# Writing the mask of three transposed scores into PSUM with VectorE, and moving the second norm's transposes two scores later

**Profile.** One profiled execution on the slowest core, in us unless ns is written; L12 is line 12 of the kernel. 1 busy time (PEld: TensorE's weight loads), 2 busy tenths in 40 slices (PEclk: granted clock), 3 DMA queues, 4 the chain that ended last, 5 costly groups with the idle time before them and its releaser, 6 DMA issues.

```text
span 114.6 us, 2414 instructions
## 1 busy us (share of the span) xinstructions
PE 107.6 (94%) x836; PEld 88.4 (77%) x836; DVE 74.9 (65%) x260; ACT 74.1 (65%) x157; POOL 29.1 (25%) x42
## 2 busy tenths in 40 slices
PE   5867999799999999999999999999999999999991
PEld 2434757467666667767799999999899999999991
DVE  5887799884376793258959577959966455662231
ACT  1437999575799588586897576556446565655630
POOL 5438970373041240040235047202000000000000
PEclk9999999976999999999999999999999999999999
DMA  2888893500500230600000000000000100000001
GB/s 45 230 285 215 176 373 137 170 21 23 163 3 0 84 108 0 181 5 6 0 0 0 0 6 3 0 0 0 6 0 3 46 6 0 0 0 0 0 6 46
DMA packets 8953, 6.71 MB, mean 59 GB/s; under 512 B 1046, under 2 KB 7374, under 8 KB 8942
## 3 DMA queue, kind: packets, MB, share of 16 engines
q1 hardware_dynamic: 7838, 5.96, 16.6%
q0 software_dynamic: 160, 0.14, 1.7%
q10 hardware_dynamic: 944, 0.46, 1.4%
HBM read 6.20 MB, written 0.26 MB: 56 GB/s over the span
## 4 chain that ended last, share of the span: by engine, by line
PE 83%; DVE 6%; DMA 3%; ACT 2%; issue 1%; SPq 1%; POOL 1%; DVEq 0%; ACTq 0%
PE bank L582 23%; PE bank L568 8%; PE bank L440 7%; PE bank L570 7%; PE bank L569 7%; PE bank L477 6%; PE bank L480 6%; PE bank L495 6%; DMA cols<-in_L_gnn_E_dram 3%; DVE junk L909 3%; PE bank L419 2%; PE bank L709 2%; PE bank L552 1%; PE bank L380 1%; PE bank L395 1%
## 5 line engine op out<-in xcount | busy, mean ns | idle before, releaser
L817 ACT ACTIVATE PT<-bank,cols 128x256 f32<-128x256 f32 x64 | 30.1, 476 | 19.0 <-PE bank L570 19.0
L582 PE MATMUL bank<-w_sb,PT 128*128 128x128 f32 x240 | 36.5, 275 | 0.0
L582 PEld LDWEIGHTS bank<-w_sb,PT 128*128 128x128 f32 x240 | 31.8, 191 | 0.0
L909 DVE CUSTOM_DVE_ANT_0 junk<-bank,maskb 128x512 bf16<-128x512 f32 x32 | 21.7, 690 | 7.0 <-PE bank L440 6.9
L568 PE MATMUL bank<-xe_part,w_part 128*128 128x256 f32 x64 | 23.3, 364 | 0.0
L768 ACT ACTIVATE PT<-bank 128x512 f32<-128x512 f32 x32 | 18.1, 595 | 4.5 <-PE bank L480 4.0
L1028 DVE SCALAR_TENSOR_TENSOR acc<-bank,wexp,acc 128x128 f32<-128x128 f32 x32 | 9.8, 345 | 14.8 <-PE bank L582 14.0
L480 PE MATMUL bank<-QA,KA 66*128 66x256 f32 x64 | 19.0, 390 | 0.0
L570 PE MATMUL bank<-xe_part,w_part 128*128 128x256 f32 x64 | 18.0, 282 | 0.0
L569 PE MATMUL bank<-xe_part,w_part 128*128 128x256 f32 x64 | 18.0, 282 | 0.0
L322 POOL TENSOR_TENSOR w_part<-w_sb,w_part 128x512 fp32r<-128x512 f32 x8 | 10.3, 1293 | 21.8 <-ACT w_part L776 21.8
(11 more groups left out here) (139 smaller groups left out, 135.4 us busy)
## 6 DMA issues: line engine op xcount, KB each, us to landing
w_sb<-in_L_ffn_W_dram SPq DMA_DIRECT2D x16, 256.0 KB, 5.1
adj_sb<-in_adj_dram SPq DMA_DIRECT2D x2, 512.0 KB, 5.6
hn_sb<-in_L_gnn_h_neigh_dram ACTq DMA_DIRECT2D x1, 256.0 KB, 3.9
x_sb<-in_x_dram SPq DMA_DIRECT2D x1, 128.0 KB, 3.1
x_sb<-in_x_dram ACTq DMA_DIRECT2D x1, 128.0 KB, 4.0
out_dram<-acc SPq DMA_DIRECT2D x1, 128.0 KB, 1.8
out_dram<-acc SPq DMA_DIRECT2D x2, 64.0 KB, 1.5
bv_bc<-in_L_gnn_bv_dram POOLq DMA_DIRECT2D x1, 64.0 KB, 4.1
```

Source lines behind the costliest of these rows:

```text
L582: last = pe.matmul(bank[S_BANK[m % 2]][:, t * P:(t + 1) * P], hid[:, n % NH_RING, t * P:(t + 1) * P], w2_sb[:, e, c, :], start=(c == 0 and ...
L817: act.activation(hid[:, n % NH_RING, :], bank[X_BANK[(NU * NX_U + n) % len(X_BANK)]][:, 0:TOK], ACT.Gelu, bias=cols[:, C_B1 + n % HALF_E:C ...
L909: dve.tensor_tensor_reduce(out=junk[:, n % 2, :], in0=bank[S_BANK[n % 2]][:], in1=maskb[:, unit[u][0] * HT + t, :], scale=1.0, scalar=-3e3 ...
```

**Starting point.**

- time, median of 3 runs: 116.31 us (115.42 to 116.66)
- the profiled execution's own time: 116.45 us
- its span: 114.6 us
- TensorE matmuls busy: 107.6 us (94%)
- DVE busy: 74.9 us (65%)
- ScalarE busy: 74.1 us (65%)
- mask matmuls (L477), 32 of 128x512: 12.9 us, mean 403 ns
- chain that ended last: TensorE 83%, DVE 6%, DMA 3%
- granted TensorE clock, mean: 0.985

**Computes.**

```python
# attention (x is first normalised; k and v come from h_neigh + E[edge_types])
scores = einsum('bhd,bnhd->bhn', q, k) / sqrt(DH)            # 512 x 8 x 512, DH = 16
mask = adjacency[:, None, :] == 0
attn = softmax(where(mask, -1e9, scores)); attn = where(mask, 0, attn)
x = x + einsum('bhn,bnhd->bhd', attn, v).reshape(512, 128) @ Wo.T + bo
# experts, on the normalised x
top_p, top_idx = top_k(softmax(xt @ Wr + br), 2); weights = top_p / top_p.sum()
xn = layernorm(xt)
h = gelu((xn * ln_g[e] + ln_b[e]) @ W1[e] + b1[e])           # 128 -> 512
y = h @ W2[e] + b2[e]                                        # 512 -> 128
x = x + sum over the two chosen experts of weights * y
```

**Patch.** Three of the transposed scores, numbers 22, 23 and 24, lose their mask matmul. DVE copies the mask from SBUF (bf16) into their bank (f32) instead, right after the second normalisation of the attention output, once the exponential has left the bank; TensorE waits for the copy and adds both scores to what lies there. Apart from this the transposes of the second norm go from after score 26 to after score 28, the router's matmuls from after score 28 to after score 30, and ScalarE's copy of the transposes from after exponential 26 to after exponential 28.

```diff
+        SEEDED = (22, 23, 24)
@@ transposed_scores(n), TensorE
                 b = bank[X_BANK[n % len(X_BANK)]]
-                pe.matmul(b[:], identb[:], maskT[:, 2 * ip:2 * ip + 2, half * TOK:(half + 1) * TOK], start=True, stop=False)
+                if n in SEEDED:
+                    pe.wait_ge(seeded, SEEDED.index(n) + 1)
+                else:
+                    pe.matmul(b[:], identb[:], maskT[:, 2 * ip:2 * ip + 2, half * TOK:(half + 1) * TOK], start=True, stop=False)
                 for k in range(2):
                     i = 2 * ip + k
                     last = pe.matmul(b[:, k * TOK:(k + 1) * TOK], KA[:, head, i * P:(i + 1) * P],
-                                     QA[:, head, half * TOK:(half + 1) * TOK], start=False, stop=(k == 1))
+                                     QA[:, head, half * TOK:(half + 1) * TOK], start=False, stop=(k == 1),
+                                     skip_group_check=n in SEEDED)
@@ main loop, TensorE
-                if n == 26:
+                if n == 28:
                     transpose_xn2(0)
-                if n == 28:
+                if n == 30:
                     route(0)
@@ DVE
+            def seed_masks(n):
+                u, r = n // NX_U, n % NX_U
+                half, ip = unit[u][0], r // G
+                dve.wait_ge(maskT_ready, half + 1)
+                dve.wait_ge(exp_done, n - len(X_BANK) + 1)
+                dve.tensor_copy(bank[X_BANK[n % len(X_BANK)]][:].rearrange("p (i t) -> p i t", i=2),
+                                maskT[:, 2 * ip:2 * ip + 2, half * TOK:(half + 1) * TOK]).then_inc(seeded, 1)
...
             normalise(1)
+            seed_masks(22)
+            seed_masks(23)
+            seed_masks(24)
             second_norms(0)
```

More of the change, by code:

```diff
@@ L191, in gnn_ffn_kernel @@
         nmax_in_first = sem("nmax_in_first")
+        seeded = sem("seeded")
         st_done, exp_done, pv_done, o_ready = sem("st_done"), sem("exp_done"), sem("pv_done"), sem("o_ready")
@@ L213, in gnn_ffn_kernel @@
         pick_at = {2: H, 4: H + 1, 6: H + 2, 8: H + 3}
+        SEEDED = (22, 23, 24)
+        SEED_AFTER_MAXIMUM = {}
         MAXIMA_BANK = [MISC] * NU + [S_BANK[0]]
@@ L1046, in _ @@
                     normalise(0)
+                if n in SEED_AFTER_MAXIMUM:
+                    seed_masks(SEED_AFTER_MAXIMUM[n])
             normalise(1)
+            seed_masks(22)
+            seed_masks(23)
+            seed_masks(24)
             second_norms(0)
```

**Forecast.** TensorE was taken to set the pace: 0.8 us of masks and a 0.2 us wait removed, less 0.2 to 0.3 us of new wait, gave 0.75 us gained, so 115.55 us, range 114.9 to 116.5 us.

**Outcome.** Slower: a run takes 0.72% more time than it did.

| | before | after |
|---|---|---|
| time, median of 20 runs | 115.75 us | 116.38 us |
| ratio, 95% interval | | 1.0072 (1.0043 to 1.0102) |
| span of the profiled execution | 114.6 us | 114.6 us |
| DVE busy | 74.9 us | 77.8 us |
| mask matmuls | 32, 12.9 us | 29, 11.2 us |

The kernel became 0.7% slower, within 1% of before, but against the forecast direction and beyond its interval. Of the changed kernel's 18 runs without the two slow ones, 14 had a granted clock of 1.00 and a median of 116.30 us, and 4 had 0.985 and 117.60 us; measured beside the first experiments, the kernel before took 115.45 us in 19 runs at 1.00 and 116.53 us in 5 at 0.985.

What follows compares the result with a forecast made beforehand.

Steps and rivals of the forecast that it cites:

- The three mask matmuls are worth 0.8 us.: TensorE, attention's second half: removing three mask matmuls saves 0.32 us behind the weighted values and 0.23 us for each other.
- No copy is waited for, and the norm's work isn't pushed back.: DVE after the attention output's normalisation: three 0.6 us copies end near 47.3 us, before norm work can start near 47.6 us.
- The norm ends 0.3 us earlier, and moving its transposes takes a wait of 0.2 us off TensorE.: Second norm: projection and norm end 0.3 us earlier; transposes two scores later remove TensorE's wait of some 0.2 us.
- forecast was 1.0: Start of the hidden layer on TensorE: about 1.0 us earlier.
- DVE's expert inputs come perhaps 0.2 us later.: ScalarE copies transposes behind two more exponentials; expert inputs, router and DVE's second normalisation come no earlier, perhaps 0.2 us later.
- TensorE will wait 0.2 to 0.3 us at the last output transposes, and behind that it is the only limit.: Last attention output's transposes: TensorE arrives near 58.8 us, normalisation ends 58.9 us; 0.2 to 0.3 us new wait, 0.75 us gain remains.

Runs made afterwards that it cites:

- the first experiments: Changed kernel with GpSimd held off the last four W1 rests until DVE's third normalisation: 115.24 us; with the fifth expert's subtraction cut in four: 115.83 us.

**Why the prediction was wrong.**

The forecast was 115.55 us, 0.75 us faster than the 116.31 us then known; measured were 116.38 us against 115.75 us, a ratio of 1.0072 (1.0043 to 1.0102). The main cause is a collision of two engines that the forecast did not look for. In the changed kernel DVE's addition of the two router weights (128x16) started 0.07 us after a 1.27 us GpSimd subtraction on W1, was shut out until that ended, and took 1.23 us instead of 0.17 us. The normalisation behind it came 1.06 us later, and TensorE stood idle 1.41 us for it. With one wait that makes GpSimd start later, and everything of the change kept, the addition took 0.17 us, the idle time 0.34 us, and the kernel 115.24 us, a ratio to the kernel before of 0.9944 (0.9905 to 0.9983).

Point by point, with distances from the second transposes of the attention output, a mark ahead of the change:

- **"The three mask matmuls are worth 0.8 us." Too large.** Score 26 comes 5.52 us behind the mark instead of 6.05: 0.53 us. The first of the three was counted at 0.32 us, as it stood in the chain of waits behind the weighted values. It gave only 0.13: 0.32 + 0.24 us for mask and scores became 0.43 us for the scores alone. So 0.19 us of the 0.32 stayed when the mask matmul went, and passed to the scores that came next. The other two gave some 0.23 us each, and about 0.05 us was lost again ahead of the next weighted values.
- **"No copy is waited for, and the norm's work isn't pushed back." Right.** The three copies took 1.87 us together, 0.62 each, and ended at 46.54 us, ahead of the projection's result at 47.17. With the copies alone, and the transposes in their old place, the kernel took 115.44 us, ratio 0.9953 (0.9910 to 0.9996).
- **"The norm ends 0.3 us earlier, and moving its transposes takes a wait of 0.2 us off TensorE." Half right.** The projection started 0.13 us earlier, 2.98 us behind the mark instead of 3.11, since only the first mask lies ahead of it. Moving the transposes was worth 0.29 us (0.82 - 0.53), and as much with the move alone. So the hidden layer began 0.82 us earlier; forecast was 1.0.
- **"DVE's expert inputs come perhaps 0.2 us later." Too small.** They came 0.43 us later (8.17 us behind the mark instead of 7.74), as the transposes themselves started 0.18 us later (6.93 us behind the mark instead of 6.75), and ScalarE, busy with exponentials, copied them 0.70 us after their start instead of 0.47.
- **"TensorE will wait 0.2 to 0.3 us at the last output transposes, and behind that it is the only limit." This is the step that failed.** The place was right and the size was not. TensorE arrived 0.84 us earlier and started 0.73 us later, so its weight load waited 1.57 us. Of these, 0.5 us are what the earlier TensorE and the later DVE make (0.84 + 0.43, less 0.77 of slack that was there before); with GpSimd held off, 0.5 us was measured, where 0.2 to 0.3 was forecast. The other 1.06 us are the collision. The forecast followed DVE and TensorE, and left GpSimd out. GpSimd's subtraction is released by ScalarE behind the third gelu, that is, by TensorE's progress. So it moved 0.83 us forward, while DVE's addition moved 0.43 us back. Before, the addition began 1.19 us ahead of GpSimd; the change took 1.26 us of that and they met.

That the collision is the cause, and not the later transposes, was tried both ways. With the move alone, and all masks by TensorE, the addition came 0.06 us after GpSimd, took 1.24 us, and the kernel 117.38 us (ratio 1.0117, 1.0032 to 1.0203). The same with GpSimd held off took 115.91 us (ratio 0.9997, 0.9950 to 1.0043), and the stretch from the mark to the router weights' transposes fell by 1.07 us. With that wait alone added to the kernel before, the stretch stayed at 17.40 us.

Without the collision the change gains 0.29 us up to those transposes (17.11 us against 17.40), not the 0.75 us of the forecast. Neither half brings this alone: the copies alone gain 0.13 us, as TensorE then waits 0.48 us for the norm, and the move alone, with GpSimd held off, loses 0.22 us.

How long the lockout lasts was shown by cutting the subtraction in four. GpSimd was then busy for 1.70 us, 0.43 us a piece, DVE's addition took 0.42 us, and the kernel 115.83 us (ratio 0.9991, 0.9946 to 1.0035). The Trainium skill, "SBUF — State Buffer", Who interferes with whom, states: "A DVE instruction with two SBUF inputs contends with a GpSimd instruction that reads SBUF". Of the port pair that the two share it says there: "Issue order, not op shape, decides who blocks." The trace agrees: the addition reads two SBUF tensors, was issued second and ended 0.03 us after GpSimd, while beside the same kind of GpSimd instruction in the kernel before (59.20 to 60.48 us) DVE's maximum of the denominators, which reads one tensor from PSUM, took its usual 0.17 us.

What stays open: the kernel before with only the added wait on GpSimd gave a ratio of 0.9967 (0.9931 to 1.0003), though its trace shows no gain from the mark on. The clock does not explain it, as at a granted clock of 1.00 it took 115.26 us against 115.68 us. TensorE reached the mark at 42.93 us in that trace, and between 43.15 and 43.54 us in those of the changed kernel and its five variants, though no edit acts ahead of the mark. Why it varies was not found. The gain of 0.29 us is therefore taken from the trace and not from a ratio; the runs at a granted clock of 1.00 put it at 0.25 us (115.20 us against 115.45 us).

**What to carry to other kernels.**

When a change makes one engine earlier and another later, follow every third engine that either of them releases, and look for pairs of DVE and GpSimd instructions whose order they reverse: a DVE instruction of 0.17 us with two SBUF inputs can cost as much as the GpSimd instruction that it meets. Put GpSimd's long work behind a wait that places it in a gap of DVE, or cut it into shorter instructions. And count a matmul that follows another tile shape by what its neighbours cost, since part of its cost can stay when it goes, as 0.19 of 0.32 us did here.

**What the runs showed of the hardware.**

- A DVE addition of two SBUF tensors that began 0.06 or 0.07 us after a 1.27 us GpSimd subtraction took 1.24 or 1.23 us instead of 0.17 us; against a piece of 0.43 us it took 0.42 us.
- In all eight kernels the last step of the fourth expert input, also with two SBUF inputs, met GpSimd in the same way, at 1.51 or 1.52 us instead of 0.43 us. No wait of TensorE for that input shows in the profiles.
- A GpSimd subtraction cut in four took 1.70 us instead of 1.27 us, so each of the three cuts cost some 0.14 us of GpSimd's time.
- DVE's copy of a 128x512 bf16 mask from SBUF into an f32 bank took 0.62 us, and TensorE's scores were added to it with no wait for the copies in the profile.
